# Ten units of a graph-attention pipeline put in another order on all four compute engines

**Trace summary.** How to read it: one execution, slowest core, us unless ns; L and a number is a source line. 1 busy time by engine, 2 the same in 40 slices (tenths; PEclk the granted TensorE clock), 3 DMA queues, 4 the chain that set the end, 5 groups by cost and what they waited for, 6 DMA issues and landing times.

```text
span 429.6 us, 5355 instructions; the slowest of 8 cores (425.3 to 429.6 us)
## 1 busy us (share of the span) xinstructions
PE 343.5 (80%) x1760; PEld 268.3 (62%) x1760; DVE 259.6 (60%) x712; ACT 225.4 (52%) x428; POOL 194.5 (45%) x184
## 2 busy tenths in 40 slices
PE   4879997964937698773998899689959898899990
PEld 3333444743715387652897697678858787698880
DVE  0735676674483246177389837772865189758476
ACT  1287799539443606632725870587048806842800
POOL 1024256430215110066039765576558547743972
PEclk9988998996877599987999999699969999999996
DMA  7549702400500100000000000200030000000011
GB/s 235 180 64 348 202 2 98 148 1 1 147 2 0 49 1 2 0 0 2 0 2 1 0 2 1 75 1 2 0 73 2 0 2 0 2 0 3 0 50 49
DMA packets 10571, 18.72 MB, mean 44 GB/s; under 512 B 1840, under 2 KB 3760, under 8 KB 10544
## 3 DMA queue, kind: packets, MB, share of 16 engines
q1 hardware_dynamic: 10544, 18.38, 14.2%
HBM read 17.33 MB, written 1.05 MB: 43 GB/s over the span
## 4 chain that ended last, share of the span: by engine, by line
PE 26%; DVE 23%; issue 21%; POOL 14%; ACT 12%; DMA 2%; DVEq 0%; POOLq 0%; SPq 0%; ACTq 0%
PE ps_c L1355 5%; POOL g_lo L483 4%; PE ps_a L1431 3%; ACT wt_a L1095 3%; POOL rstd_q L488 3%; DVE scrap L697 3%; PE ps_a L1323 3%; POOL x_state L497 2%; POOL x_state L494 2%; DVE h_lo L829 2%; PE ps_d L1333 2%; PE ps_d L1311 2%; DVE stats_q L782 2%; PE ps_b L1377 2%; PE ps_a L1438 2%
## 5 line engine op out<-in xcount | busy, mean ns | idle before, releaser
L483 POOL TENSOR_TENSOR g_lo<-elu_t,g_hi 128x512 fp32r<-128x512 f32 x48 | 62.7, 1326 | 13.5 <-ACT elu_t L1125 12.7
L488 POOL TENSOR_TENSOR rstd_q<-var_q,half 128x2 f32<-128x2 f32 (+1 forms) x27 | 19.3, 715 | 89.7 <-DVE var_q L789 89.5
L1455 PE MATMUL ps_d<-w_hi,g_hi 128*128 128x256 f32 x192 | 48.8, 291 | 5.4 <-ACT g_hi L1125 5.4
L1455 PE MATMUL ps_d<-w_lo,g_hi 128*128 128x256 f32 x192 | 47.3, 283 | 0.0
L1455 PEld LDWEIGHTS ps_d<-w_hi,g_hi 128*128 128x128 f32 x192 | 36.9, 192 | 6.5 <-ACT g_hi L1125 6.3
L1431 PE MATMUL ps_a<-h_hi,w_hi 128*128 128x256 f32 (+1 forms) x96 | 35.1, 372 | 6.9 <-ACT h_hi L1116 6.6
L463 POOL TENSOR_SCALAR wt_bc<-wt_bc,inv 128x512 f32<-128x512 f32 x24 | 16.6, 711 | 48.4 <-DVE inv L646 48.4
L1455 PEld LDWEIGHTS ps_d<-w_lo,g_hi 128*128 128x128 f32 x192 | 36.9, 192 | 0.2
L838 DVE TENSOR_TENSOR ps_d<-ps_d,x_state 128x512 f32<-128x512 f32 x12 | 8.3, 695 | 42.6 <-POOL x_state L497 36.4
L1431 PE MATMUL ps_a<-h_hi,w_lo 128*128 128x256 f32 (+1 forms) x96 | 33.6, 356 | 0.0
L1438 PE MATMUL ps_a<-h_lo,w_hi 128*128 128x256 f32 (+1 forms) x96 | 28.5, 370 | 5.3 <-DVE h_lo L829 5.2
(11 more groups left out here) (158 smaller groups left out, 883.5 us busy)
## 6 DMA issues: line engine op xcount, KB each, us to landing
w_stage<-in_ff_w SPq DMA_DIRECT2D x16, 256.0 KB, 6.6
w_stage<-in_adjT SPq DMA_DIRECT2D x8, 256.0 KB, 8.3
adj_in<-in_adj SPq DMA_DIRECT2D x8, 256.0 KB, 3.1
adj_in<-in_ff_w SPq DMA_DIRECT2D x8, 256.0 KB, 2.9
xT<-in_xT SPq DMA_DIRECT2D x2, 512.0 KB, 5.4
wg<-in_gat_w SPq DMA_DIRECT2D x2, 512.0 KB, 8.9
x<-in_x SPq DMA_DIRECT2D x2, 512.0 KB, 8.5
out<-x SPq DMA_DIRECT2D x4, 256.0 KB, 2.6
```

Of the source, the lines that this page charges most:

```text
L483: nc.gpsimd.tensor_tensor(g_lo[:, c, :], whole[:, c % 2, :], g_hi[:, c, :].bitcast(F32), ALU.subtract).then_inc(q_glo, 1)
L488: nc.gpsimd.tensor_tensor(rstd[:, which, cols], var[:, which, cols], half[:, cols], ALU.pow)\
L1455: nc.tensor.matmul(ps_y[:, i // 2, (i % 2) * D:(i % 2 + 1) * D], g_hi[:, c, i * P:(i + 1) * P], w2(w, layer(q), c), start=(c == 0 and w is ...
```

**Starting point.**

| | before |
|---|---|
| time, median of 3 runs | 434.27 us (433.14 to 435.0) |
| the profiled execution's own time | 431.3 us |
| its span (slowest core) | 429.6 us |
| spans of the eight cores | 425.3 to 429.6 us |
| mean granted TensorE clock, by core | 0.911 to 0.919 |
| TensorE matmul busy | 343.5 us, 80% |
| VectorE busy | 259.6 us, 60% |
| ScalarE busy | 225.4 us, 52% |
| GpSimd busy | 194.5 us, 45% |

**Task.**

```
x, adj: 16 graphs, 512 nodes, 256 features
mask = (adj > 0) | eye
# two-layer GAT: 4 heads of 128 features, then one of 256
xl = x @ W1;  e = leaky_relu(asrc[s] + adst[d], 0.2);  attn = softmax over s of where(mask, e, -1e9)
h  = elu(attn^T xl + b1)               # layer one, 4 heads side by side
h  = attn2^T (h @ W2) + b2             # layer two, one head
x1 = layernorm(x + h)
# three layers of attention and feed-forward
for l in range(3):
    si, sj = x @ attn_w[l, :256], x @ attn_w[l, 256:]
    attn = softmax over j of where(mask, leaky_relu(si + sj + attn_b[l], 0.2), -inf)
    h = layernorm(x + attn @ x, g1, beta1)
    x = layernorm(h + gelu(h @ W1 + b1) @ W2 + b2, g2, beta2)
out = layernorm(x1 + x)
```

**Change tried.** ELU: `min(e, 1) - 1` goes from VectorE to GpSimd (`elu_low`), and VectorE does the final maximum after the copy of the turned tile and not before it. The reciprocal of unit 8 goes ahead of the first norm's end, that of unit 9 stays behind the halves of h. Layer two of the second graph (projection, row, transposes, product) is issued ahead of the loop, and so are its masks, exponentials and copies on the other engines. VectorE copies two turned tiles of unit 6 and none of unit 9. The later weight pieces are split two for each step from 16 on; pieces 8 to 15 are split before the loop.

```diff
         def late_pieces(q):
-            return STEP_PIECES[q] if q < len(STEP_PIECES) else ()
+            return range(min(EARLY + 2 * q, PIECES), min(EARLY + 2 * q + 2, PIECES))
...
+        def vector_tiles(k):
+            return {UNIT_OF_TWO[0]: (0, 2), UNIT_OF_TWO[1]: ()}.get(k, (0,))
...
# GpSimd
+            def elu_low(g):
+                pool.wait_ge(s_eluexp, g + 1)
+                nc.gpsimd.tensor_scalar(elu_t[:, g % 2, :], elu_t[:, g % 2, :], 1.0, -1.0, ALU.min, ALU.add)\
+                    .then_inc(s_elum, 1)
...
             normalise(5)
+            elu_low(4)
             split_lo(range(6, 8))
-            add_bias(1)
+            elu_low(5)
+            split_lo(range(8, 10))
             normalise(6)
             gat_inverse_deviation(0)
             normalise(7)
-            split_lo(range(8, 12))
+            elu_low(6)
+            split_lo(range(10, 12))
+            elu_low(7)
+            add_bias(1)
             inverse_deviation(0, first_half, q_var1, 1, q_rstd1)
             inverse_deviation(0, second_half, q_var1, 2, q_rstd1)
+            split_lo(range(12, EARLY))
             gat_inverse_deviation(1)
...
# VectorE
             def elu(g):
-                dve.wait_ge(s_eluexp, g + 1)
...
-                nc.vector.tensor_scalar(elu_t[:, h % 2, :], elu_t[:, h % 2, :], 1.0, -1.0, ALU.min, ALU.add)\
-                    .then_inc(s_elum, 1)
                 dve.wait_ge(s_elum, g + 1)
...
             invert(3)
+            masked(5, range(0, 2))
+            keep_vector_turned(3)
             elu(2)
-            masked(5, range(0, 2))
-            keep_first_turned(3)
             masked(5, range(2, NB))
...
             invert(6)
+            keep_vector_turned(6)
+            keep_vector_turned(6, 2)
             elu(5)
-            keep_first_turned(6)
...
             invert(7)
-            keep_first_turned(7)
+            keep_vector_turned(7)
             norm(0)
+            invert(8)
             norm_end(0)
+            elu(6)
+            keep_vector_turned(8)
             gat_first_terms(0)
             dve.wait_ge(q_small, 16 * SMALL)
             first_own_terms(0)
-            invert(8)
-            elu(6)
-            keep_first_turned(8)
             prepare(0)
             elu(7)
             make_mask(3, range(2, NB))
             clear_diagonal(3)
+            masked(9)
+            shifts(9)
...
             h_lo_part(0, 1)
-            masked(9)
-            shifts(9)
             invert(9)
-            keep_first_turned(9)
             norm(1)
...
# ScalarE
             elu_exp(5)
+            gat_keep_turned(6, 1)
+            gat_keep_turned(6, 3)
             bend(7)
-            exps_and_turned(7)
+            for i in range(NB):
+                exponent(7, i)
+            split_hi(range(8, 10))
...
             elu_exp(6)
-            split_hi(range(8, 10))
+            split_hi(range(10, 12))
...
-            split_hi(range(10, 12))
             bends(0)
+            elu_exp(7)
             exps(0)
-            elu_exp(7)
+            for i in range(NB):
+                keep_xl2(1, i)
             keep_turned(0)
-            keep_xl2(1, 0)
-            keep_xl2(1, 1)
-            keep_h(0, 0)
-            keep_xl2(1, 2)
-            keep_xl2(1, 3)
-            keep_h(0, 1)
             bend(9)
             for i in range(NB):
                 exponent(9, i)
-            for j in range(1, NB):
-                gat_keep_turned(9, j)
+            gat_keep_turned(9, 0)
+            gat_keep_turned(9, 1)
+            keep_h(0, 0)
+            gat_keep_turned(9, 2)
+            gat_keep_turned(9, 3)
+            split_hi(range(12, EARLY))
+            keep_h(0, 1)
...
# TensorE
-            head(7, [lambda: key_row(0)])
+            head(7, (), [lambda: key_row(0)])
+            project_two(1, range(NB))
             turn_weights(0, range(0, 2))
+            row_two(1)
             turn_weights(0, range(2, NB))
             attend(0)
-            project_two(1, range(0, 2))
+            weights_two(1, range(0, 2))
             turn_n(0, 0)
-            project_two(1, range(2, NB))
+            weights_two(1, range(2, NB))
+            attend_two(1)
             turn_n(0, 1)
-            row_two(1)
-            for f in range(2):
-                for c in range(2):
-                    first_product(0, c, (f,))
-            first_product(0, 2)
-            weights_two(1)
-            attend_two(1)
             for q in range(STEPS):
                 more = q + 1 < STEPS
-                if q:
-                    for f in range(2):
-                        for c in range(2):
-                            first_product(q, c, (f,))
-                for c in range(2 if q else 3, FB):
-                    first_product(q, c, row=c == ROW_AT and more and q > 0)
-                if q == 0:
-                    key_row(1)
+                for f in range(2):
+                    for c in range(2):
+                        first_product(q, c, (f,))
+                for c in range(2, FB):
+                    first_product(q, c, row=more and c == (ROW_AT if q else FB - 1))
                 hi_products(q, 0)
```

More of the change, by code:

```diff
@@ L220, in graph_kernel @@
         MASK_SET = (0, 1, 2, 0)
-        STEP_PIECES = (range(12, 16), range(16, 19), range(19, 22), range(22, 24))
         def late_pieces(q):
-            return STEP_PIECES[q] if q < len(STEP_PIECES) else ()
+            return range(min(EARLY + 2 * q, PIECES), min(EARLY + 2 * q + 2, PIECES))
         def attention_mask(q):
@@ L245, in row_of, with turned @@
             return ps_two[:, 0] if k == UNIT_OF_TWO[1] else ps_row[:, k % 2]
-        def turned(k, j):
-            return ps_agg[:, j % 2] if k == UNIT_OF_TWO[1] else gat_ps_turn[:, j % 2]
+        def turned(j):
+            return gat_ps_turn[:, j % 2]
         def ff_bank(c):
@@ L356, in graph_kernel @@
         SMALL, VECTORS = 4, 6
+        def vector_tiles(k):
+            return {UNIT_OF_TWO[0]: (0, 2), UNIT_OF_TWO[1]: ()}.get(k, (0,))
         def wait_turned(engine, k, j):
-            if j == 0:
-                engine.wait_ge(s_wtT0, k + 1)
+            by_vector = sum(len(vector_tiles(n)) for n in range(k))
+            if j in vector_tiles(k):
+                engine.wait_ge(s_wtT0, by_vector + vector_tiles(k).index(j) + 1)
             else:
-                engine.wait_ge(s_wtT, (NB - 1) * k + j)
+                engine.wait_ge(s_wtT, NB * k - by_vector + len([n for n in range(j + 1) if n not in vector_tiles(k)]))
         def wait_turned_read(engine, k, j):
@@ L435, in _ @@
             broadcast(att_w.rearrange("p l j d -> p (l j d)"), t["attn_w"][1:L].rearrange("l d -> (l d)"), q_const)
+            load_weights(range(STAGES, STAGES + NB))
             load_adj(3, range(0, 2))
-            load_weights(range(STAGES, 12))
+            load_weights(range(STAGES + NB, EARLY))
             load_adj(3, range(2, NB))
-            load_weights(range(12, PIECES))
+            load_weights(range(EARLY, PIECES))
             for b in range(B):
@@ L513, in _ @@
             normalise(1)
+            elu_low(0)
             pool.wait_ge(s_const, 16 * N_CONST)
@@ L517, in _ @@
             normalise(2)
+            elu_low(1)
             split_lo(range(0, 2))
             normalise(3)
+            elu_low(2)
             split_lo(range(2, 4))
             normalise(4)
+            elu_low(3)
             split_lo(range(4, 6))
             normalise(5)
+            elu_low(4)
             split_lo(range(6, 8))
-            add_bias(1)
+            elu_low(5)
+            split_lo(range(8, 10))
             normalise(6)
@@ L646, in invert, with keep_vector_turned @@
                 nc.vector.reciprocal(gat_inv[:, k % 3, :], gat_total[:, k % 3, :]).then_inc(s_inv, 1)
[L648 to L651, removed]
+            def keep_vector_turned(k, j=0):
+                dve.wait_ge(s_turn, NB * k + j + 1)
+                wait_turned_read(dve, k, j)
+                nc.vector.tensor_copy(wtT[:, j, :], turned(j)).then_inc(s_wtT0, 1)
             def elu(g):
                 b, h = divmod(g, HEADS)
-                dve.wait_ge(s_eluexp, g + 1)
                 if b:
@@ L888, in _ @@
             masked(2, range(0, 2))
-            keep_first_turned(0)
+            keep_vector_turned(0)
             masked(2, range(2, NB))
@@ L896, in _ @@
             invert(1)
+            masked(3, range(0, 2))
+            keep_vector_turned(1)
             elu(0)
-            masked(3, range(0, 2))
-            keep_first_turned(1)
             masked(3, range(2, NB))
@@ L907, in _ @@
             invert(2)
-            elu(1)
             masked(4, range(0, 2))
@@ L911, in _ @@
             keep_destination(1)
-            keep_first_turned(2)
+            keep_vector_turned(2)
+            elu(1)
             masked(4, range(2, NB))
@@ L927, in _ @@
             invert(4)
+            keep_vector_turned(4)
             elu(3)
-            keep_first_turned(4)
             make_mask(2, range(2, NB))
```

(30 more changed lines are left out.)

**After the run.** New time over old: 0.963, so faster.

| | before | changed |
|---|---|---|
| time, median of 4 runs | 434.63 us (433.14 to 435.96) | 427.98 us (416.9 to 437.03) |
| ratio | | 0.963 (0.953 to 0.974) |
| spans of the eight cores, median | 428.6 us | 413.2 us |
| TensorE matmul busy | 343.5 us, 80% | 339.3 us, 82% |
| GpSimd busy | 194.5 us, 45% | 208.7 us, 50% |

By the ratio the 434.63 us become 418.6 us. The profiled execution of the changed kernel took 416.9 us.

What follows compares the result with a forecast made beforehand. The prediction took the kernel around 170 to 200 us to be bound by waiting, not by an engine. Its sum was 434 - 6 (layer two) - 2 (reciprocal) - 2 (ELU), loop 0, = 424 us, range 416 to 432.

Steps and rivals of the forecast that it cites:

- the loop keeps its length, with two weight pieces fewer in its first step: 0: In the loop: two weight pieces fewer in its first step were to leave its length unchanged, 0 us.
- The second graph's layer two ahead of the loop: Around 170 to 200 us: second graph's attention product ends near 173, 10 us earlier; net gain 6 us after 4 go back.
- About 4 us go back: VectorE's norm of the second graph stands behind the second half of the first graph's h, returning about 4 us.
- The reciprocal of unit 8, the last head, 2 us: Reciprocal, at 127.37 before, becomes free about 6 us sooner; terms then wait for the turned tile, so 2 us counted.
- The ELU's first operation off VectorE, 2 us: Over the heads: it leaves VectorE's queue ahead of a copy TensorE awaits; 2 us after GpSimd's extra work.
- The strongest way to the other side: GpSimd's longer queue makes norm factors 4 us late each, VectorE slowed, projection fully on path: 438 us; chance of slower 0.10.

**Why the prediction was right in direction and too small in size.**

The kernel became 3.7% faster (0.963, 0.953 to 0.974), 434.6 to about 418.6 us; forecast were 424 us, in a range of 416 to 432. The sum was 6 + 2 + 2 us before the loop and 0 in it. Measured were 5.6 us before the loop, by the medians of eight cores, and 10.4 us in it. That the time lies in the range is in part luck: about half of the gain that was forecast came, and the larger part of the measured one came from a stage that the sum put at nothing.

- **The failed step: "the loop keeps its length, with two weight pieces fewer in its first step: 0".** This is the main cause of the outcome. The feed-forward weights are split piece by piece, a high part on ScalarE and a low part on GpSimd. The kernel before split 4, 3, 3 and 2 pieces in the first four steps, and the later ones pass through a two-slot buffer. A third piece in a step can be loaded only after GpSimd has split the first, behind that step's norm factors; ScalarE waited 13.89 and 14.04 us for it, with the cast of the next step's h queued behind. h was late by about 4.8 us each time, TensorE stood still for 3.20 and 3.36 us, and its granted clock in the ten microseconds from the first pause on was 0.66 against 1.00. The change splits two pieces in each step and the wait is gone. With the old 3, 3, 2 put back into the changed kernel its loop grew by 7.6 us, at the same number of pieces; with only the grouping 6, 2, 2, 2 put into the kernel before, its loop shrank by 6.2 us, at the old number. The prediction counted the pieces of the first step and did not ask what the last piece of the later steps waits for, though the view of the waits has a line for it: ScalarE, released by the load, 27.9 us in two waits.
- **The second graph's layer two ahead of the loop: right in kind.** Its attention product ended at 177.90 us, not 173 (before: 183.57). The projection, put at 7 us, took 9.9 us, and the first graph's attention product started at 157.03 and not at 153. Moved alone into the kernel before, layer two gave 2.6 us between the first graph's layer-two product and the loop's first product with the second feed-forward weights, nearly all that the full change gained there (2.8).
- **"About 4 us go back" through the norm that now stands behind the second half of h: too much.** The forecast let the later norm delay the terms, VectorE's products with the attention weights, and so the key row, the matmuls that turn these terms into a row for step 1. From the end of layer two's attention product to the key row it took 18.7 us before and 19.3 after. The norm started 2.6 us behind the product's end (before, its first half ran during the product), and the scalings took 5.26 us beside GpSimd as forecast, but GpSimd then ran out of work, and five of the eight terms took 0.43 us where before six took 1.2 to 1.5 us.
- **The reciprocal of unit 8, the last head, 2 us: worth more by itself, nothing in sum.** With it put back behind the norm's end and the terms, together with the ELU maximum and the copy that go with it, the stretch over the last two heads took 35.4 to 35.7 us and not 30.9, so this place is worth 4.6 us; yet the stretch is 30.9 us in the kernel before too. The traces show where it goes, and no run isolates it: the last head's transposes start 3.1 us earlier than before, but TensorE then waits 2.28 us for a copy that stands behind the ELU's part on GpSimd, and the product runs with the key row inside it and at a granted clock of 0.52 instead of 0.96.
- **The ELU's first operation off VectorE, 2 us: the wait was there, its worth is not isolated.** In the kernel before, on six of eight cores, this operation of head 4 took 3.63 to 3.71 us beside GpSimd's bias, ahead of a copy for which TensorE waited 3.55 us on the slowest core; the stretch that holds it became 2.8 us shorter. The change moved the operation and the bias. With the operation alone back on VectorE it took 0.43 us there, and the cores' spans had a median of 413.5 us, against 413.2; so with the bias away the operation's place was not worth anything that can be seen.
- **The strongest way to the other side, GpSimd's longer queue: partly there.** Head 6 was scaled 2.9 us after its reciprocal was ready (114.59 after 111.69), with the subtractions of two weight pieces in between, and its transposes started 2.4 us later than before, counted from the first graph's layer-two product. Over the two heads this only used up what the earlier reciprocal gave.

**What to carry to other kernels.**

A load that refills a small ring is a wait in disguise: count, for each stage, how many pieces it takes from the ring against the slots that are free when the stage begins, and find the engine whose queue frees the next one. When an engine's in-order queue has optional work in front of needed work, the cost is the wait of the last optional piece, not its busy time; here a cast of 0.62 us cost about 4 us in each of two steps. And read the waits for the whole program before calling a stage unchanged, even where the diff changes only a table of ranges. When a change moves two things that run beside each other, a run that puts back one of them does not price the other.

**What the runs showed of the hardware.**

- GpSimd's speed depends on the operation: at 128x512, multiply by a scalar took 0.70 us, minimum and add 1.92 us, both with a single tensor as input (1.4 and 3.8 ns for an element of a partition). "GPSIMD Engine Reference" of the Trainium skill, section Engine selection, calls one-input work roughly line-rate on GpSimd; the second operation, at 2.7 times the time of the first, does not fit that, and the measurement decides.
- VectorE's operations on SBUF stretch beside GpSimd: the four scalings took 5.26 us under GpSimd's subtractions, 2.51 under the scaling of a head and 1.38 with GpSimd idle; a term took 0.42 alone and up to 2.45. The ELU's first operation took 0.41 us alone and 3.65 us where it started under a subtraction and the bias followed; it ended 0.3 us behind the bias. The Trainium skill, "SBUF — State Buffer", section SBUF: two separate sides, says that the port pair of the two engines is an exclusive lock, held for a whole instruction; the 1.3 us of each scaling beside subtractions of 1.3 us agree with that.
- Where TensorE paused for 3.2 us, its granted clock was 0.66 over ten microseconds from the pause on, a mean of its two levels, 1.2 and 2.4 GHz; without the pause it was 1.00. A step with the pause was about 4 us longer, and 1 us more was lost in the step behind the second one.
